# An attention and expert kernel on eight cores: its masks, its reciprocals and the order of its queues are changed

### Which function is being tuned?

```python
x = x + attn(layernorm(x), Wq, bq, Wk, bk, Wv, bv, Wo, bo)
#   scores = einsum('bgrsd,bgswd->bgrsw', q, k_win)    k_win: 64 keys around each token
#   out    = einsum('bgrsw,bgswd->bgrsd', softmax(scores), v_win) @ Wo + bo
x = x + ffn(layernorm(x), router_w, router_b, expert_w)
#   gate   = renormalised softmax of the six largest router logits
#   out    = sum over e of (t @ expert_w[e]) * gate[:, e]
```

### Which lines change?

- The far mask: far becomes a tile of [128, 2, 128], one copy of the mask for each group of 32 rows. SF issues eight matmuls of 32 rows by 128 columns instead of four of 64 rows by 256 columns. GpSimd builds it with eight affine selects of 32 partitions x 256 elements (a new step UP 1, with its own semaphore far_up) instead of four of 64 x 128 within UP 0.
- The reciprocals of PV are written behind the values in the same PSUM bank (inverses) instead of the SBUF tile rden, and PD reads them there. The next user of a PV bank therefore waits for PD instead of for the reciprocal. rden makes place for a small unused tile.
- All four order lists are laid out anew. PE_ORDER gains five entries, F 19 to F 23; with F 17 and F 18 seven dummy matmuls stand among the attention steps, against two before. No other step is added or dropped, apart from UP 1.

The diff, with parts of the ACT and DVE lists left out:

```diff
 POOL_ORDER = [
-    ("LP", 0), ("LP", 1), ("UP", 0), ("LP", 2), ("LP", 3), ("E", 3), ("V2", 0), ("PL", 0), ("PL", 1), ("E", 1), ("BO", 1), ("BO", 2), ("BO", 0),
-    ("V2", 1), ("PL", 2), ("PL", 3), ("E", 11), ("WA", 0), ("PL", 4), ("V2", 2), ("PL", 5), ("E", 5), ("WA", 1), ("E", 13), ("WA", 2), ("E", 9), ("M",
-    1), ("E", 7), ("M", 2), ("M", 4), ("E", 15), ("PL", 6), ("PL", 7), ("V2", 3), ("MY", 0), ("M", 9), ("M", 10), ("M", 12), ("BO", 3), ("MY", 1),
-    ("M", 17), ("WA", 3), ("M", 18), ("M", 20), ("MY", 2), ("M", 25), ("M", 26), ("M", 28), ("MY", 3),
+    ("LP", 0), ("LP", 1), ("UP", 0), ("LP", 2), ("UP", 1), ("E", 3), ("LP", 3), ("V2", 0), ("BO", 1), ("PL", 0), ("BO", 0), ("E", 1), ("PL", 1), ("E",
+    7), ("V2", 1), ("PL", 2), ("V2", 2), ("E", 5), ("PL", 3), ("WA", 0), ("E", 9), ("E", 13), ("PL", 4), ("PL", 5), ("V2", 3), ("WA", 1), ("BO", 2),
+    ("PL", 6), ("PL", 7), ("M", 1), ("E", 11), ("M", 2), ("WA", 2), ("M", 4), ("MY", 0), ("M", 9), ("BO", 3), ("M", 10), ("E", 15), ("WA", 3), ("M",
+    12), ("MY", 1), ("M", 17), ("M", 18), ("M", 20), ("MY", 2), ("M", 25), ("M", 26), ("M", 28), ("MY", 3),
 ]
...
 ACT_ORDER = [
...
-    ("TC", 0), ("WQ", 0), ("WQ", 1), ("Q", 0), ("Q", 1), ("TC", 1), ("E", 3), ("E", 1), ("E", 2), ("RW", 0), ("VT", 0), ("Q", 2), ("E", 5), ("TC", 2),
-    ("V2", 0), ("ST", 0), ("PH", 0), ("Q", 3), ("ST", 1), ("Q", 6), ("PH", 1), ("E", 6), ("E", 0), ("E", 8), ("E", 4), ("Q", 5), ("VT", 1), ("Q", 4),
...
+    ("TC", 0), ("WQ", 0), ("WQ", 1), ("Q", 0), ("Q", 1), ("TC", 1), ("VT", 0), ("E", 3), ("E", 0), ("V2", 0), ("E", 2), ("E", 1), ("E", 4), ("Q", 2),
+    ("ST", 0), ("VT", 1), ("TC", 2), ("PH", 0), ("Q", 3), ("ST", 1), ("VT", 2), ("Q", 5), ("V2", 2), ("E", 7), ("V2", 1), ("PH", 1), ("Q", 4), ("ST",
+    2), ("E", 8), ("PH", 2), ("E", 10), ("Q", 6), ("E", 5), ("Q", 7), ("ST", 3), ("OT", 0), ("VT", 3), ("PH", 3), ("E", 13), ("RW", 0), ("E", 12),
...
 DVE_ORDER = [
...
-    ("LA", 0), ("LV", 0), ("LA", 1), ("LV", 1), ("LX", 0), ("LX", 1), ("WK", 0), ("EX", 0), ("TC", 0), ("LA", 2), ("LA", 4), ("K", 0), ("LV", 2),
-    ("UP", 0), ("LX", 2), ("LA", 3), ("S", 0), ("LV", 3), ("SM", 0), ("LX", 3), ("LX", 4), ("S", 1), ("K", 1), ("SM", 1), ("VT", 0), ("QM", 0), ("QM",
-    1), ("E", 2), ("S", 2), ("SM", 2), ("PV", 0), ("S", 3), ("SM", 3), ("QM", 2), ("K", 2), ("VT", 1), ("PD", 0), ("E", 0), ("QM", 3), ("RW", 0),
...
-    ("R", 36), ("R", 37), ("R", 38), ("M", 23), ("R", 39), ("M", 7), ("M", 27), ("MA", 1), ("M", 30), ("M", 15), ("M", 29), ("MA", 3), ("M", 31),
...
+    ("LA", 0), ("LV", 0), ("LA", 1), ("LV", 1), ("LX", 0), ("WK", 0), ("LX", 1), ("LA", 2), ("LV", 2), ("TC", 0), ("EX", 0), ("LA", 4), ("K", 0),
+    ("UP", 0), ("LX", 2), ("LA", 3), ("S", 0), ("SM", 0), ("K", 1), ("LV", 3), ("VT", 0), ("S", 1), ("SM", 1), ("QM", 0), ("LX", 3), ("LX", 4), ("E",
+    2), ("S", 2), ("SM", 2), ("QM", 1), ("VT", 1), ("K", 2), ("E", 0), ("VT", 2), ("QM", 2), ("S", 3), ("SM", 3), ("E", 4), ("PV", 0), ("QM", 3),
...
+    ("R", 37), ("R", 38), ("R", 39), ("M", 29), ("M", 15), ("M", 30), ("MA", 2), ("M", 7), ("M", 27), ("MA", 3), ("M", 23), ("M", 31),
...
 PE_ORDER = [
     ("F", 0), ("F", 1), ("F", 2), ("F", 3), ("F", 4), ("F", 5), ("F", 6), ("F", 7), ("F", 8), ("F", 9), ("F", 10), ("F", 11), ("F", 12), ("F", 13),
-    ("T", 0), ("F", 14), ("F", 15), ("F", 16), ("K", 0), ("Q", 0), ("Q", 1), ("S", 0), ("T", 1), ("VT", 0), ("K", 1), ("S", 1), ("Q", 2), ("MT", 0),
-    ("T", 2), ("SF", 0), ("ST", 0), ("MT", 1), ("Q", 3), ("SF", 1), ("ST", 1), ("Q", 6), ("Q", 5), ("S", 2), ("Q", 4), ("PV", 0), ("S", 3), ("VT", 1),
-    ("MT", 2), ("K", 2), ("SF", 2), ("ST", 2), ("MT", 3), ("PV", 1), ("VT", 2), ("SF", 3), ("ST", 3), ("OT", 0), ("Q", 7), ("S", 4), ("WO", 0), ("PV",
-    2), ("S", 5), ("F", 17), ("MT", 4), ("F", 18), ("PV", 3), ("SF", 4), ("ST", 4), ("MT", 5), ("OT", 1), ("SF", 5), ("X2T", 0), ("ST", 5), ("WO", 1),
-    ("LG", 0), ("S", 6), ("M", 1), ("PV", 4), ("S", 7), ("MT", 6), ("M", 5), ("VT", 3), ("SF", 6), ("PV", 5), ("ST", 6), ("MT", 7), ("X2T", 1), ("OT",
-    2), ("SF", 7), ("ST", 7), ("LG", 1), ("WO", 2), ("M", 0), ("M", 2), ("M", 6), ("M", 8), ("M", 9), ("M", 4), ("M", 13), ("M", 3), ("M", 11), ("M",
-    14), ("M", 12), ("X2T", 2), ("M", 10), ("LG", 2), ("M", 22), ("M", 19), ("PV", 6), ("M", 17), ("PV", 7), ("M", 16), ("OT", 3), ("M", 21), ("WO",
-    3), ("M", 18), ("M", 20), ("M", 7), ("X2T", 3), ("M", 23), ("LG", 3), ("M", 25), ("M", 24), ("M", 26), ("M", 30), ("M", 27), ("M", 28), ("M", 15),
-    ("M", 29), ("M", 31),
+    ("T", 0), ("F", 14), ("F", 15), ("F", 16), ("K", 0), ("Q", 0), ("Q", 1), ("S", 0), ("T", 1), ("VT", 0), ("K", 1), ("S", 1), ("MT", 0), ("Q", 2),
+    ("VT", 1), ("SF", 0), ("ST", 0), ("MT", 1), ("F", 17), ("T", 2), ("S", 2), ("Q", 3), ("K", 2), ("SF", 1), ("ST", 1), ("VT", 2), ("Q", 5), ("MT",
+    2), ("S", 3), ("Q", 4), ("PV", 0), ("SF", 2), ("ST", 2), ("Q", 7), ("MT", 3), ("S", 4), ("Q", 6), ("PV", 1), ("SF", 3), ("ST", 3), ("MT", 4),
+    ("F", 18), ("OT", 0), ("VT", 3), ("S", 5), ("WO", 0), ("F", 19), ("PV", 2), ("SF", 4), ("ST", 4), ("F", 20), ("MT", 5), ("PV", 3), ("S", 6), ("F",
+    21), ("F", 22), ("X2T", 0), ("F", 23), ("OT", 1), ("SF", 5), ("ST", 5), ("MT", 6), ("WO", 1), ("LG", 0), ("S", 7), ("M", 0), ("SF", 6), ("MT", 7),
+    ("PV", 4), ("ST", 6), ("PV", 5), ("M", 1), ("SF", 7), ("OT", 2), ("ST", 7), ("WO", 2), ("X2T", 1), ("M", 6), ("LG", 1), ("M", 4), ("M", 2), ("M",
+    14), ("PV", 6), ("PV", 7), ("M", 8), ("M", 9), ("M", 5), ("M", 11), ("M", 10), ("OT", 3), ("M", 3), ("M", 13), ("X2T", 2), ("M", 12), ("WO", 3),
+    ("M", 16), ("M", 19), ("LG", 2), ("M", 21), ("M", 18), ("M", 22), ("X2T", 3), ("M", 17), ("LG", 3), ("M", 20), ("M", 25), ("M", 29), ("M", 30),
+    ("M", 24), ("M", 15), ("M", 26), ("M", 28), ("M", 7), ("M", 27), ("M", 23), ("M", 31),
 ]
...
-        far = sb("far", [P, P], BF16)
+        far = sb("far", [P, SUB // QB, P], BF16)
...
-        rden = sb("rden", [P, 2, PER_TILE * PAIRS], F32)
+        spare = sb("spare", [P, 8], F32)
...
+        def inverses(k):
+
+            return misc_bank(("PV", k))[:, PER_TILE * PAIRS * VW:PER_TILE * PAIRS * (VW + 1)]
...
-            nc.gpsimd.memset(far[:, :], 0.0).then_inc(ones_up, 1)
+            nc.gpsimd.memset(far[:, :, :], 0.0).then_inc(ones_up, 1)
...
-                if kind == "UP":
+                if kind == "UP" and k == 0:
                     nc.gpsimd.affine_select(out=ident_b[:, :], in_=ident_b[:, :], compare_op=ALU.not_equal, fill=1.0, base=0,
                                             pattern=[[-1, P]], channel_multiplier=1).then_inc(masks_up, 1)
-                    for r in range(2):
-                        part = far[r * SUB:(r + 1) * SUB, :]
+                    for r in range(RG):
                         pool.wait_ge(masks_up, 1 + r)
-                        nc.gpsimd.affine_select(out=part, in_=part, compare_op=ALU.is_ge, fill=FAR, base=0,
-                                                pattern=[[1, P]], channel_multiplier=-1).then_inc(masks_up, 1)
-                    for r in range(2):
-                        part = far[r * SUB:(r + 1) * SUB, :]
-                        pool.wait_ge(masks_up, 3 + r)
-                        nc.gpsimd.affine_select(out=part, in_=part, compare_op=ALU.is_ge, fill=FAR, base=WINDOW - 1,
-                                                pattern=[[-1, P]], channel_multiplier=1).then_inc(masks_up, 1)
-                    for r in range(RG):
-                        pool.wait_ge(masks_up, 5 + r)
                         part = upper_f[grp(r), :, :]
                         nc.gpsimd.affine_select(out=part, in_=part, compare_op=ALU.is_gt, fill=0.0, base=0,
                                                 pattern=[[0, PER_GROUP], [-1, QB]], channel_multiplier=1).then_inc(masks_up, 1)
-                    pool.wait_ge(masks_up, 5 + RG)
+                    pool.wait_ge(masks_up, 1 + RG)
+                if kind == "UP" and k == 1:
+                    for r in range(RG):
+                        if r > 0:
+                            pool.wait_ge(far_up, r)
+                        part = far[grp(r), :, :]
+                        nc.gpsimd.affine_select(out=part, in_=part, compare_op=ALU.is_ge, fill=FAR, base=0,
+                                                pattern=[[-QB, SUB // QB], [1, P]], channel_multiplier=-1).then_inc(far_up, 1)
+                    for r in range(RG):
+                        part = far[grp(r), :, :]
+                        pool.wait_ge(far_up, RG + r)
+                        nc.gpsimd.affine_select(out=part, in_=part, compare_op=ALU.is_ge, fill=FAR, base=WINDOW - 1,
+                                                pattern=[[QB, SUB // QB], [-1, P]], channel_multiplier=1).then_inc(far_up, 1)
+                    pool.wait_ge(far_up, 2 * RG)
...
-                    dve.wait_ge(masks_up, 5 + RG)
+                    dve.wait_ge(masks_up, 1 + RG)
...
```

(24 more changed lines are left out.)

### Where does the old version spend its time?

One profiled execution on the slowest core, in us unless ns is written; L12 is line 12 of the kernel. 1 busy time (PEld: TensorE's weight loads), 2 busy tenths in 40 slices (PEclk: granted clock), 3 DMA queues, 4 the chain that ended last, 5 costly groups with the idle time before them and its releaser, 6 DMA issues.

```text
span 100.0 us, 2536 instructions; the slowest of 8 cores (98.6 to 100.0 us)
## 1 busy us (share of the span) xinstructions
PE 91.1 (91%) x903; PEld 71.0 (71%) x903; DVE 68.6 (69%) x213; ACT 49.4 (49%) x104; POOL 61.0 (61%) x70
## 2 busy tenths in 40 slices
PE   5979887999979979999999999999989999999950
PEld 4748674777747747786788888888758888888840
DVE  5377597408982997988599992915478975855681
ACT  5003577899379969403987565110233470064200
POOL 6557470089959946990405799998554578005920
PEclk9999999999999999999999999999999999999999
DMA  2999997337427000000000000000000000000031
GB/s 61 142 262 243 315 308 285 67 148 216 118 95 216 0 3 7 0 7 0 0 0 10 0 0 0 0 0 0 0 0 0 7 0 0 0 27 26 0 105 52
DMA packets 3035, 6.80 MB, mean 68 GB/s; under 512 B 336, under 2 KB 1616, under 8 KB 3024
## 3 DMA queue, kind: packets, MB, share of 16 engines
q1 hardware_dynamic: 3024, 6.65, 23.2%
HBM read 6.12 MB, written 0.52 MB: 66 GB/s over the span
## 4 chain that ended last, share of the span: by engine, by line
PE 60%; DVE 14%; issue 7%; ACT 7%; POOL 6%; DMA 2%; DVEq 0%; POOLq 0%
PE a_ps L953 27%; PE e_ps L953 16%; PE a_ps L898 3%; PE misc L927 3%; POOL rstd L424 3%; DMA xh<-x_in 2%; ACT we_h L497 2%; ACT prob_h L508 2%; ACT prob L502 2%; POOL upper_f L418 2%; DVE o L683 2%; PE a_ps L876 2%; PE misc L921 2%; DVE qm L661 2%; DVE acc L735 1%
## 5 line engine op out<-in xcount | busy, mean ns | idle before, releaser
L438 POOL TENSOR_TENSOR prob_l<-prob,prob_h 128x1024 f16<-128x1024 f32 x8 | 17.4, 2184 | 5.9 <-ACT prob_h L508 5.8
L953 PE MATMUL a_ps<-we_h,x_h 128*128 128x512 f32 x40 | 16.4, 410 | 0.0
L953 PE MATMUL a_ps<-we_h,x_l 128*128 128x512 f32 x40 | 15.8, 395 | 0.0
L953 PE MATMUL a_ps<-we_l,x_h 128*128 128x512 f32 x40 | 15.7, 394 | 0.0
L449 POOL TENSOR_TENSOR acc_p<-acc_p,tmp 128x512 f32<-128x512 f32 x8 | 10.4, 1296 | 4.3 <-ACT tmp L536 3.9
L431 POOL TENSOR_TENSOR we_l<-we_raw,we_h 128x512 fp32r<-128x512 f32 x8 | 10.7, 1340 | 3.7 <-ACT we_h L497 3.7
L735 DVE SCALAR_TENSOR_TENSOR acc<-a_ps,gate,acc 128x256 f32<-128x256 f32 x18 | 8.7, 482 | 2.7 <-PE a_ps L953 2.3
L502 ACT ACTIVATE prob<-a_ps 128x1024 f32<-128x1024 f32 x8 | 8.2, 1023 | 4.5 <-PE a_ps L898 4.4
L449 POOL TENSOR_TENSOR acc_p<-tmp 128x512 f32<-128x512 f32 x4 | 5.2, 1299 | 8.5 <-ACT tmp L536 8.4
L536 ACT ACTIVATE tmp<-e_ps,gate 128x256 f32<-128x256 f32 x15 | 6.3, 471 | 7.3 <-POOL acc_p L449 6.7
L497 ACT ACTIVATE we_h<-we_raw 128x512 fp32r<-128x512 f32 x16 | 9.2, 634 | 0.0
(11 more groups left out here) (138 smaller groups left out, 199.5 us busy)
## 6 DMA issues: line engine op xcount, KB each, us to landing
we_raw<-ew SPq DMA_DIRECT2D x8, 512.0 KB, 5.3
x<-xr_in SPq DMA_DIRECT2D x1, 512.0 KB, 11.3
out<-y SPq DMA_DIRECT2D x4, 128.0 KB, 1.8
xh<-x_in SPq DMA_DIRECT2D x3, 128.0 KB, 3.5
xh<-x_in SPq DMA_DIRECT2D x1, 256.0 KB, 5.3
wo<-wo_in SPq DMA_DIRECT2D x1, 256.0 KB, 10.6
w<-w_in SPq DMA_DIRECT2D x1, 195.5 KB, 4.6
w<-w_in SPq DMA_DIRECT2D x1, 144.0 KB, 4.7
```

What stands on the lines that cost most here:

```text
L438: nc.gpsimd.tensor_tensor(prob_l2[:, k % 2], prob2[:, k % 2], prob_h2[:, k % 2], ALU.subtract).then_inc(pl_pool, 1)
L953: last = nc.tensor.matmul(eb, x[:, c, toks], w[:, 2 * g:2 * g + 2, c, :], start=(n == 0), stop=(n == len(parts) - 1))
```

### How fast was the old version?

| what | us |
|---|---|
| median of three runs | 102.23 |
| the profiled execution: its own time | 102.05 |
| its span on the slowest core (core 7; the eight reach from 98.6 to 100.0) | 100.0 |
| TensorE (PE) busy | 91.1 |
| VectorE (DVE) busy | 68.6 |
| GpSimd (POOL) busy | 61.0 |
| ScalarE (ACT) busy | 49.4 |

### What was expected?

TensorE was taken as the bound, other engines counting only where it waits. Terms -0.6 (start), -0.6 (SF), 0 (dummies), -0.45 (reciprocals), -0.35 (end) made -2.0 on 102.05: 100.05, stated as 100.2 us, range 98.9 to 102.5.

### What happened to the run time?

New time over old: 0.9765, so faster.

The changed kernel takes **100.02 us** (99.33 to 101.02) against 102.23: a ratio of 0.9765, with an interval of 0.9735 to 0.9794. Both medians are of four runs. Medians are over all executions of a kernel, ratios leave out those in which one die fell behind the other or the time was over 1.5% above the kernel's best, so the two can differ. The prediction said 100.2 with a range of 98.9 to 102.5, so the time was met within 0.2 us. That is partly luck: two terms were priced too low (reciprocals, end) and two too high (start, SF), these errors made up for each other, and the step on the dummies was wrong.

The account below looks back on a forecast made before the run.

Parts of the forecast that it names:

- reciprocals: PD reading them from PSUM takes 0.3 us; the wait before the last attention transpose goes: -0.45 us, or -0.3 at least.
- end: VectorE after TensorE's last unit but one: MA 3 before M 23 leaves 2.4 us of 2.74: -0.35 us, between 0 and -0.6.
- start: Masks and early VectorE steps: T 1 no longer waits, ST 0 starts 1.4 us earlier; -0.6 us in the sum.
- SF: Far mask on TensorE: step falls from 0.33 to 0.25 us, eight times, saving 0.6 us, between 0 and 1.6.
- the step on the dummies: Attention steps on TensorE: five more, 1.2 us of work, offset by waits; counted as zero, -0.9 to +1.4 us; no clock gain.
- the lead: At the start: ST 0, T 2, MT 1 and VT 1 through at about 17.6, 0.6 us ahead, bounds 0.1 to 1.2.
- the walk: Following the new lists by adding trace steps: ST 0 at about 15.5; later some 1.1 us of bare TensorE waits.
- The first rival: Four row groups at once in SF: 0.016 us a matmul saves 1.6 us in place of 0.6, giving 99.2 us; chance 0.13.
- The slow rival: Attention: score banks (a_ps, one buffer) become the bound and the kernel gets slower, 103.1 us; chance 0.12.
- The rival that the layout gives nothing beside the edits: Start lead lost at T 2, dummies cost half of 1.2 us: -0.45 net, 101.8 and up to 102.5 us; chance 0.15.

Follow-up runs that it names:

- run 2: Changed kernel with the old SF form alone (four matmuls of 64 rows by 256 columns, four selects in UP 1): 100.32 us, ratio 0.981.
- run 5: Changed kernel with the eight mask matmuls of each SF issued a second time: 99.83 us, ratio 0.9747.
- Run 6: Changed kernel with the two loops of SF exchanged, so both matmuls of one bank and row group follow each other: 100.23 us, ratio 0.9706.
- run 9: Kernel before the change without its two dummies F 17 and F 18: 102.2 us, ratio 0.9993.
- run 7: Changed kernel without the five new dummies F 19 to F 23: 102.85 us, ratio 0.9893.
- run 1: Changed kernel's new order lists with both code edits undone (old SF and far mask, reciprocals in SBUF tile rden): 101.45 us, ratio 0.9927.
- run 3: Changed kernel with the reciprocals back in SBUF tile rden and the old, shorter PV bank wait: 104.69 us, ratio 1.0246.
- run 4: Changed kernel with the reciprocals back in SBUF tile rden and SF's mask matmuls doubled to 16: 105.89 us, against 102.47 for the kernel before.
- run 11: Changed kernel with the end of the old order (M 23 and M 29 change places, VectorE ends M 29, MA 3, M 31): 100.83 us, ratio 0.9868.

### Why was the prediction right, and where not?

- **The start: -0.6 forecast, nothing measured on the slowest core.** LP 2, T 1 without a wait and LP 3 came as forecast. But on core 5 ST 0 gained 0.6 us instead of 1.4, T 2 came at 17.50, just past the 16.6 to 17.4, and ST 0, T 2, MT 1 and VT 1 are through at 18.22, where before they took until 17.88 + 0.33 = 18.2. In the mean over the cores the lead is 0.1 us, at the edge of my 0.1 to 1.2. The step that failed is the walk's price for LV 3: behind GpSimd's E 3 it costs 1.11 us, and a wait of 0.62 us at SF 0 took the place of the one removed. Where LV 3 gets in ahead of E 3, ST 0 comes about when I said, or earlier. No run has the early steps of the new lists alone.
- **SF: 0.25 us a step forecast, 0.12 measured.** The first rival had the step right (0.13), and its 99.2 us not: the 1.2 us of work are worth 0.3 to 0.5 us in the time (run 2), and 1 us added again costs nothing that the time shows (run 5). What failed there and in my -0.6 is to count TensorE's work in the attention stretch at its full length, where waits for other engines take up part of it. The Trainium skill, TensorE: Matmul & The Clock Gate, section Measured speedup vs the span model, puts four row tiles at one matmul's time plus some 4 ns each; the step of 0.12 us for two such fours agrees in size. Run 6, where neighbours in the list share a row group, has the same, so it neither bears this out nor speaks against it.
- **The dummies: wrong.** "The clock is granted in full in every stretch with two of them, so there is nothing to win by it" read the clock from a kernel whose orders keep it without any dummy (run 9), and carried it over to orders that don't (run 7: 0.50 granted on five cores, +1.3 us by the ratios). My zero for them was a cost of their 1.2 us offset by waits; what they do in the new layout is to keep the clock.
- **The reciprocals: right in kind, much too small.** All PDs take 0.28 us, and the wait before OT 3 went. But I credited only that one, -0.45. Against run 1, run 2 puts them at 1.1 us, most of it in the attention stretch. In the new layout TensorE stands behind a PD there with nothing else to do, and with the new SF the slow PDs also come with XN 0's meeting with GpSimd's E and with the loss of the clock (runs 3 and 4); that one leads to the other is argued, not shown. I costed a PD at the earlier trace rows's good 0.29 wherever its lead might be lost, and didn't ask what the new orders do with the old price.
- **The end: -0.35 forecast, -0.8 measured** (run 11 by the medians, -1.1 by the ratios; by the rows 2.74 to 2.1 us, -0.65). The term was undersized.
- **The slow rival** (score banks) didn't appear: S waits once, 0.3 us, for an exponential. The rival that the layout gives nothing beside the edits didn't either, though run 1 shows how near it was: the orders alone give 0.7 us.

Added up from the runs, in this order: orders -0.7, reciprocals -1.1, SF -0.4, in all -2.2. My terms for the orders (start, dummies, end) gave -0.95. Terms don't add freely: without the reciprocals the new SF makes the kernel slower (104.69 against 101.45), with them faster.

### What carries over to other kernels?

Price a slow instruction in the new order, not in the old: an operand moved out of the memory that GpSimd shares was worth little where the old orders had hidden the wait, and decided over 4 us in the new ones, once SF was short (1.1 us with the old SF). Ask of a dummy matmul not only what it costs but what the clock does without it, and read that on all cores, in a kernel with the same order; in the time it shows as a spread between runs. Work saved on the busiest engine is worth less than its length where that engine also waits: 1.2 us of it gave 0.3 to 0.5 here. Adding the same work once tells how much of it arrives, and the mean over the cores shows it sooner than the slowest core. Compare a core with the same core: LV 3 met GpSimd on four cores of eight and not on the others.

### What was not expected of the hardware?

- **TensorE's clock fell without any long idle time.** The longest wait there in run 3 is 1.2 us. In run 7 the engine was busy 1.33, 1.08 and 0.90 of 2.00 us in three slices before the clock went to 0.50, in run 3 0.73 and 1.24 in two. Core 0 of run 3 was busy only 2.15 of the 4 us from 35 on, with one wait of 1.85, and kept 0.999, so a thin stretch doesn't always lead to it.
- **A VectorE instruction with one tensor from SBUF is held up by GpSimd as well.** XN (a tensor_scalar of 128 x 256) took 1.30 to 1.43 us instead of 0.36, LV 3 with two elements a partition 0.95 to 1.25 instead of 0.16. Which of the two starts first decides: where LV 3 started even 0.02 us ahead of E 3 (core 0 of the changed kernel), it took 0.16. My prediction watched only the form with two. The Trainium skill, SBUF — State Buffer, section Who interferes with whom, names tensor_scalar among the operations whose faster modes take the ports shared with GpSimd, and says the later one blocks fully; both rows agree, ending together with GpSimd's part or just behind it.
- **Eight bf16 matmuls of 32 rows by 128 columns step in 0.12 us, whatever the order of their row groups** (runs 5 and 6), while the f32 ones of the same shape in ST take 0.041 us each.
